# Attention's pairs written out; expert groups of 256 and of 128 rows, and search steps numbered through

**Profile.** The page is one execution under the profiler, slowest core; times in us unless marked ns, Lnnn a source line. Parts: engine busy times, 40 slices in busy tenths (PEclk is TensorE's granted clock), DMA queues, the critical chain, the costliest instruction groups (busy, mean ns, idle before and its releaser), DMA issues. The chain is left out here.

```text
span 1972.3 us, 38372 instructions
## 1 busy us (share of the span) xinstructions
PE 1823.6 (92%) x12324; PEld 1270.2 (64%) x12324; DVE 1414.0 (72%) x4191; ACT 748.1 (38%) x1800; POOL 1012.6 (51%) x709
## 2 busy tenths in 40 slices
PE   6887689999999999999999999999639999999997
PEld 3444356666666666666666666666428888888886
DVE  7888826777777787777876777777647677655654
ACT  5666523333323333333333233333214434444443
POOL 0000047677777777777767777777412222344443
PEclk8778789999999999999999999999869999999999
DMA  8999730001000000001000000000055555676662
GB/s 345 409 393 390 279 104 16 30 22 32 30 27 27 29 27 30 26 29 33 27 26 30 27 27 29 27 32 15 23 173 184 192 171 195 191 242 227 204 213 72
DMA packets 135249, 226.98 MB, mean 115 GB/s; under 512 B 35454, under 2 KB 103815, under 8 KB 135022
## 3 DMA queue, kind: packets, MB, share of 16 engines
q1 hardware_dynamic: 118862, 203.90, 29.8%
q0 software_dynamic: 14928, 20.88, 3.2%
q10 hardware_dynamic: 1360, 1.00, 0.2%
HBM read 180.53 MB, written 37.28 MB: 110 GB/s over the span
## 5 line engine op out<-in xcount | busy, mean ns | idle before, releaser
L953 POOL TENSOR_TENSOR att_swapped<-att_swapped,att_sin_t 128x784 f32<-128x784 f32 x192 | 355.7, 1852 | 410.2 <-ACT att_swapped L863 409.4
L961 POOL TENSOR_TENSOR att_rot<-att_rot,att_swapped 128x784 f32<-128x784 f32 x192 | 355.5, 1852 | 70.1 <-DVE att_rot L1039 64.7
L666 PE MATMUL pj<-att_x,att_wqk 128*128 128x392 f32 x768 | 298.8, 512 | 9.9 <-DMA att_sin_t<-in_c_sin 9.9
L863 ACT ACTIVATE att_swapped<-pj 128x784 f32<-128x784 f32 x192 | 158.0, 823 | 374.0 <-PE pj L674 295.7
L1714 POOL DMA_INDIRECT out<-ffn_y,ffn_token x112 | 113.8, 1016 | 282.8 <-DVE ffn_y L1466 262.7
L736 PEld LDWEIGHTS s_bank<-att_rot 64*128 64x128 f32 (+1 forms) x3072 | 211.5, 162 | 60.2 <-issue 12.3
L1685 ACT ACTIVATE ffn_hid<-ffn_h,ffn_b 128x256 f32<-128x256 f32 x336 | 134.9, 474 | 280.7 <-PE ffn_h L1597 279.4
L1610 PE MATMUL ffn_o<-ffn_w,ffn_hid 128*128 128x192 f32 x1344 | 229.2, 327 | 0.0
L1049 DVE TENSOR_TENSOR att_sm<-s_bank,att_mask 128x528 f32<-128x528 f32 x192 | 135.8, 707 | 121.5 <-PE s_bank L736 116.5
L1610 PEld LDWEIGHTS ffn_o<-ffn_w,ffn_hid 128*128 128x128 f32 x1344 | 217.0, 190 | 0.6 <-issue 0.3
L1039 DVE TENSOR_TENSOR att_rot<-pj,att_cos_t 128x784 f32<-128x784 f32 x192 | 186.1, 969 | 42.5 <-ACT att_swapped L863 36.7
(11 more groups left out here) (167 smaller groups left out, 2757.8 us busy)
## 6 DMA issues: line engine op xcount, KB each, us to landing
tok_patches<-in_patches SPq DMA_DIRECT2D x98, 768.0 KB, 8.8
ffn_w<-in_w SPq DMA_DIRECT2D x112, 576.0 KB, 4.8
att_x<-xT SPq DMA_DIRECT2D x32, 392.0 KB, 2.8
ffn_rows<-dispatched SPq DMA_DIRECT2D x56, 196.0 KB, 2.7
h_rows<-tok_hs SPq DMA_DIRECT2D x98, 96.5 KB, 8.3
att_hres<-h_rows SPq DMA_DIRECT2D x32, 193.0 KB
ffn_b<-in_b SPq DMA_DIRECT2D x56, 96.0 KB, 5.3
ffn_fix_rows<-dispatched SPq DMA_DIRECT2D x24, 196.0 KB, 2.5
```

The lines of the kernel that those rows point to most:

```text
L666: ins = pe.matmul(out(side), lhs(side, slice(0, 128), 1 - side, side), rhs(side, slice(0, 128), 1 - side, side), start=first, stop=not first)
L863: act.activation(swapped[:, n % 2].rearrange("p t i n -> p t (i n)"), pj[QK_SLOT[n]][:, ::-1, 0:2 * N], ACT.Copy).then_inc(qk_swapped, 1)
L953: pool.tensor_tensor(swapped[:, n % 2], swapped[:, n % 2], sin_t[:, n % 2].unsqueeze(2).broadcast_to([128, 2, 2, N]), ALU.mult).then_inc(q ...
L961: pool.tensor_tensor(dst, dst, swapped[:, n % 2], ALU.add).then_inc(qk_rotated, 1)
```

**Timings so far.**

| | before |
|---|---|
| time, median of 3 runs | 1974.2 us (1973.91 to 1977.31) |
| profiled execution | 1974.09 us, its span 1972.3 us |
| TensorE matmul, busy | 1823.6 us (92%), 12324 instructions |
| VectorE, busy | 1414.0 us (72%) |
| GpSimd, busy | 1012.6 us (51%) |
| ScalarE, busy | 748.1 us (38%) |
| 400 to 800 us (attention) | TensorE 394.00 of 400.00 us, granted clock 1.00, DMA share 0.09 |
| 1590 to 1650 us (experts, search) | TensorE 56.58 of 60.00 us |
| 1700 to 1900 us (experts, late) | TensorE 200.00 of 200.00 us, VectorE 123.50, DMA share 0.70, 223 GB/s |
| last instruction of the plan (VectorE) | starts at 1447.07 us, takes 0.36 us |
| a small instruction of the plan (1x56) | 0.18 to 0.20 us |
| DMA share after it | 0.43 in 1450 to 1452 us, 0.00 in 1452 to 1456 us |
| first load of the experts stage | issued at 1457.77 us |

**Reference program.**

```python
h = tok(x)                                        # (64, 196, 192)
h = h + attn(layernorm(h))                        # 6 heads, decay mask, group norm, gate
xf = layernorm(h).reshape(-1, 192)                # N = 12544, E = 8
probs = softmax(xf @ switch_w + switch_b)
prob_max, routes = max(probs), argmax(probs)
sort_idx = lexsort((-prob_max, routes))           # rank within the expert
keep = rank < capacity                            # capacity = 1.25 * N / E = 1960
hid = gelu(buf[e] @ w1[e] + b1[e])                # 192 -> 768
o = hid @ w2[e] + b2[e]                           # 768 -> 192
out = h + where(keep, o[routes, rank], xf) * prob_max
```

**Patch.** The 28 looped pairs of attention are written out on all engines. The 56 groups of 256 rows become 48 groups of 256 and 9 of 128; the plan gets the part that places the odd halves and, where more than 48 whole groups are needed, the whole ones that are left over, in two halves each. The search takes two numbered probes in every group; one number (PSTEPS + 1) makes the tables for ties and has no count. With 12 rounds in place of 14, every group of the last six rounds mends one of the first 24 (four in a round in place of three).

```diff
-NG = (TOKENS + E * (G - 1)) // G
 SLOTS = 4
-NG += -NG % SLOTS
+TILES = (TOKENS + E * 127) // 128
+WHOLE = TILES // 2 // SLOTS * SLOTS - SLOTS * (TILES // 2 % SLOTS == 0)
+SINGLE = TILES - 2 * WHOLE
+NG = WHOLE + SINGLE
 ROW = D + 4
 EMPTY = 16384.0
 PSTEPS = 28
 ISTEPS = 14
-TRIES = 2 * SLOTS - 1
-PROUNDS = PSTEPS // TRIES
-EARLY = PROUNDS + ISTEPS // TRIES
-ROUNDS_OF_GROUPS = NG // SLOTS
+PROBES = PSTEPS + 2 + ISTEPS
+EARLY = -(-(PROBES // 2 + 1) // SLOTS)
+ROUNDS_OF_GROUPS = WHOLE // SLOTS
...
+def plan_singles(dve, chain, plan, over, below, groups):
+
+    NK, kept, ng, number = plan.NK, plan.kept, plan.ng, plan.number
+    odd, odd_cum, odd_row = plan.odd, plan.odd_cum, plan.odd_row
+    s_at, s_e, s_row, s_one = plan.s_at, plan.s_e, plan.s_row, plan.s_one
+    wide = [1, SINGLE, E]
+    chain.link(dve.tensor_scalar(kept[:], kept[:], 128.0, None, ALU.add))
+    chain.link(dve.tensor_tensor(over, kept[:].unsqueeze(2).broadcast_to([1, E, NK]), plan.sizes[:], ALU.is_gt))
+    chain.link(dve.tensor_reduce(odd[:], over, AX.X, ALU.add))
+    chain.link(dve.tensor_tensor(odd[:], odd[:], ng[:], ALU.subtract))
+    chain.link(dve.tensor_tensor(below, plan.upto[:], odd[:].unsqueeze(1).broadcast_to([1, E, E]), ALU.mult))
+    chain.link(dve.tensor_reduce(odd_cum[:], below, AX.X, ALU.add))
+    chain.link(dve.scalar_tensor_tensor(out=odd_row[:], in0=ng[:], scalar=float(G), in1=plan.region[:],
+                                        op0=ALU.mult, op1=ALU.add))
+
+    chain.link(dve.tensor_scalar(plan.spill[:], plan.cum[:, E - 1:E], -float(WHOLE), 0.0, ALU.add, ALU.max))
+    chain.link(dve.scalar_tensor_tensor(out=s_at[:], in0=plan.spill[:].broadcast_to([1, SINGLE]), scalar=-2.0,
+                                        in1=plan.single[:, 0], op0=ALU.mult, op1=ALU.add))
+    chain.link(dve.tensor_tensor(s_one[:], s_at[:].unsqueeze(2).broadcast_to(wide),
+                                 odd_cum[:].unsqueeze(1).broadcast_to(wide), ALU.is_ge))
+    chain.link(dve.tensor_reduce(s_e[:], s_one[:], AX.X, ALU.add))
+    chain.link(dve.tensor_tensor(s_one[:], s_e[:].unsqueeze(2).broadcast_to(wide),
+                                 number[:, 0:E].unsqueeze(1).broadcast_to(wide), ALU.is_equal))
+    chain.link(dve.tensor_tensor(s_one[:], s_one[:], odd_row[:].unsqueeze(1).broadcast_to(wide), ALU.mult))
+    chain.link(dve.tensor_reduce(s_row[:], s_one[:], AX.X, ALU.add))
+    chain.link(dve.tensor_scalar(plan.s_past[:], s_e[:], float(E), float(E * REGION), ALU.is_ge, ALU.mult))
+    chain.link(dve.tensor_tensor(s_row[:], s_row[:], plan.s_past[:], ALU.add))
+
+    half, g_e, g_row = plan.valid[:, WHOLE:], plan.g_e[:, WHOLE:], plan.g_row[:, WHOLE:]
+    chain.link(dve.tensor_tensor(g_row, g_row, plan.single[:, 1], ALU.add))
+    chain.link(dve.tensor_tensor(g_row, g_row, s_row[:], ALU.subtract))
+    chain.link(dve.tensor_tensor(g_row, g_row, half, ALU.mult))
+    chain.link(dve.scalar_tensor_tensor(out=s_row[:], in0=g_row, scalar=1.0 / G, in1=s_row[:], op0=ALU.mult, op1=ALU.add))
+    chain.link(dve.tensor_tensor(g_e, g_e, s_e[:], ALU.subtract))
+    chain.link(dve.tensor_tensor(g_e, g_e, half, ALU.mult))
+    chain.link(dve.scalar_tensor_tensor(out=s_e[:], in0=g_e, scalar=1.0 / G, in1=s_e[:], op0=ALU.mult, op1=ALU.add))
+    chain.link(dve.tensor_copy(groups[:, WHOLE:, 1], s_row[:]))
+    chain.link(dve.tensor_scalar(groups[:, WHOLE:, 0], s_e[:], float(E - 1), None, ALU.min))
...
-            for r in range(2):
-                for par in range(2):
-                    pair(r, par)
-            with pe.Fori(2, PAIRS // 2) as r:
+            for r in range(PAIRS // 2):
                 for par in range(2):
                     pair(r, par)
...
+            for i, s in singles:
+                free_slot(i, s)
+                load(i * S + s, s)
+                load_limit(i * S + s, s)
...
+            def start_probe(q):
+
+                if q < PSTEPS:
+                    try_limit(q, 0)
+                elif q == PSTEPS:
+                    fold_hits(dve.tensor_tensor(hit[:], prob, limit[:, :, 0:1].broadcast_to(wide), ALU.is_gt))
+                elif PSTEPS + 1 < q < PROBES:
+                    try_limit(q - 2, 1)
+
+            def end_probe(q):
+
+                if q < PSTEPS:
+                    judge(q, 0)
+                elif q == PSTEPS:
+                    sum_hits(PSTEPS)
+                    chain.link(dve.tensor_scalar(short[:], hits[:], -1.0, float(CAP), ALU.mult, ALU.add))
+                elif q == PSTEPS + 1:
+                    chain.link(dve.tensor_tensor(unlike[:], prob, limit[:, :, 0:1].broadcast_to(wide), ALU.not_equal))
+                    chain.link(dve.scalar_tensor_tensor(out=late[:], in0=unlike[:], scalar=2 * EMPTY,
+                                                        in1=tid[:].unsqueeze(1).broadcast_to(wide), op0=ALU.mult, op1=ALU.add))
+                elif q < PROBES:
+                    judge(q - 2, 1)
+                    if q == PROBES - 1:
+                        dve.nop().then_inc(limits_ready, 1)
+
+            def early_group(i, s):
 
                 number_tokens(i, s)
-                k = i * TRIES + 2 * s
-                if s:
-                    judge(k - 1, phase)
-                try_limit(k, phase)
-                judge(k, phase)
-                if s + 1 < S:
-                    try_limit(k + 1, phase)
-                elif phase == 1:
-                    dve.nop().then_inc(limits_ready, 1)
+                q = 2 * (i * S + s)
+                if q:
+                    end_probe(q - 1)
+                start_probe(q)
+                end_probe(q)
+                start_probe(q + 1)
                 combine(i, s, lambda t: rows[:, s, t, D + 2:D + 3], lambda t: rows[:, s, t, 0:D])
...
+                n = tiles(i) * 128
                 for m in range(FM):
...
-                    pe.matmul(h_out(m), w1[:, s, m * 128:(m + 1) * 128], xfT[:, s, 1 - m % 2], start=(m < 4),
+                    pe.matmul(h_out(m)[:, 0:n], w1[:, s, m * 128:(m + 1) * 128], xfT[:, s, 1 - m % 2, 0:n], start=(m < 4),
...
-                for t in range(T):
+                for t in range(tiles(i)):
                     for m in range(FM):
...
-                        ins = pe.matmul(o_bank[s % 2][:, t * D:(t + 1) * D], hid[:, s, m, t * 128:(t + 1) * 128],
+                        ins = pe.matmul(o_bank[(i * S + s) % 2][:, t * D:(t + 1) * D], hid[:, s, m, t * 128:(t + 1) * 128],
...
-            def count_hits(n):
-
-
-                pe.wait_ge(counted, n + 1)
+            def count_hits(q):
+
+                if q == PSTEPS + 1 or q >= PROBES:
+                    return
+                pe.wait_ge(counted, q + 1 if q <= PSTEPS else q)
...
                 up(i, s)
                 turn_next(i, s)
-                count_hits(i * TRIES + (2 * s + phase))
+                count_hits(2 * (i * S + s))
                 down(i, s)
-                if s + 1 < S:
-                    count_hits(i * TRIES + (2 * s + 1 + phase))
+                count_hits(2 * (i * S + s) + 1)
```

More of the change, by code:

```diff
@@ L99, in constants @@
     NK = -(-TOKENS // G)
+    single = np.arange(SINGLE, dtype=f)
     fill = np.zeros((128, 2 * ROW), f)
@@ L114, in constants @@
         "c_fill": fill,
-        "c_sizes": np.broadcast_to(np.arange(NK, dtype=f) * G, (E, NK)).reshape(1, -1).copy(),
+        "c_sizes": np.broadcast_to(np.arange(NK, dtype=f) * G + 128, (E, NK)).reshape(1, -1).copy(),
         "c_upto": np.tril(np.ones((E, E), f)).reshape(1, -1),
-        "c_group": np.arange(NG, dtype=f).reshape(1, -1),
+        "c_group": np.concatenate([np.arange(WHOLE, dtype=f), WHOLE + single // 2]).reshape(1, -1),
+        "c_single": np.stack([single, single % 2 * 128]).astype(f).reshape(1, -1),
     }
@@ L469, in __init__ @@
         self.valid = sb("valid", [1, NG])
+        self.single = sb("single", [1, 2, SINGLE])
+        self.odd, self.odd_cum = sb("odd", [1, E]), sb("odd_cum", [1, E])
+        self.odd_row, self.spill = sb("odd_row", [1, E]), sb("spill", [1, 1])
+        self.s_at, self.s_e = sb("s_at", [1, SINGLE]), sb("s_e", [1, SINGLE])
+        self.s_row, self.s_past = sb("s_row", [1, SINGLE]), sb("s_past", [1, SINGLE])
+        self.s_one = sb("s_one", [1, SINGLE, E])
         self.ends = sb("ends", [1, E + 1], I32)
@@ L473, in __init__ @@
                       (self.upto[:].rearrange("p x y -> p (x y)"), a["c_upto"]), (self.number[:], a["c_group"]),
+                      (self.single[:].rearrange("p x y -> p (x y)"), a["c_single"]),
                       (self.fill[:].rearrange("p x y -> p (x y)"), a["c_fill"]))
@@ L643, in _ @@
             load_x(2, 0)
-            with sp.Fori(1, PAIRS // 2 - 1) as r:
+            for r in range(1, PAIRS // 2 - 1):
                 for par in range(2):
@@ L1271, in _ @@
             scratch.append(rot[0:1, 0, 0].rearrange("p t i n -> p (t i n)"))
[L1272 to L1278, removed]
+            over = scratch[0][:, 0:E * plan.NK].rearrange("p (e k) -> p e k", e=E)
```

(80 more changed lines are left out.)

22 lines of the change are left out of this document (13 added, 9 removed).

**Forecast.** TensorE was taken to bound attention and experts. The sum was 1974.2 - 21.6 (group mix) - 3.4 (tie wait) - 1.9 (end) + 1 (probes) + 3 (plan) - 4 (pairs) = 1947.3 us; predicted 1947 us, range 1937 to 1957.

**Effect.** The kernel now needs 1.9% less time.

The kernel after takes 1938.12 us (median of 4 runs, 1936.79 to 1939.05) against 1974.06 us of the kernel before, run beside it: a ratio of 0.9813, interval 0.98 to 0.9825, or 35.9 us less. The forecast was 1947 us.

A forecast was written before the change was run, and what follows sets the result against it.

The forecast's parts named there:

- The main reason: Attention and experts: TensorE bounds both stages, so work taken off it in the experts comes off the end.
- Eight groups fewer give 68.6 us: Experts: dropping eight of 56 groups of 256 rows, 8.57 us each, gives back 68.6 us.
- A group of 128 rows was put at 5.2 us: Late experts: 3.2 us up to the second product, weight loads unshrunk, and 1.95 us for it; nine cost 47 us.
- No wait for the weights of small groups: Late experts: weights don't shrink, but DMA is busy about 0.70 and four slots run ahead, so no wait expected.
- The wait of 3.4 us at the tie tables goes: Search in the experts: TensorE's single wait, 3.4 us, goes, since one probe number is left without a count.
- An eighth probe in each early round adds 1 us: Early rounds of the experts: an eighth probe in each adds about 1 us.
- The longer plan costs 3 us of its 6: Plan before the experts: 25 more small VectorE instructions, about 6 us, only about 3 us on the path.
- Written-out pairs give 4 us: Attention: 28 pairs written out instead of looped, at 0.1 to 0.3 us each, give 4 us.
- The feared cost of fetching straight code: Attention, 28 pairs: TensorE waiting 1.6 us a pair would lose 45 us, ending at 1992 us; chance of slower 0.05.
- A shorter end gives 1.9 us: Last group of the experts: one scatter instead of two and halved combining take 1.9 us less.

**Why the prediction was right, and where its sizes were off.**

The kernel was forecast at 1947 us (1937 to 1957). It took 1938.1 us, near the lower end, 35.9 us less than before, where 26.9 us less were expected. The main reason held. The main cause is the mix of groups: with the 56 groups of 256 rows put back and all else left as changed, the kernel took 1968.4 us, 30 us more than the changed one (28 us if each is set against the kernel before that was run beside it). Late in the experts stage TensorE is busy all the time (200 of 200 us), and eight groups of 8.57 us against nine of 4.53 us come off its end.

- **Eight groups fewer give 68.6 us.** Right: a group of 256 rows takes 8.57 us in both traces.
- **A group of 128 rows was put at 5.2 us, 3.2 us of it up to the second product. This is the term that was mis-sized.** It takes 4.53 us, of which 2.58 us come before the second product and 1.95 us are the second product. The estimate left the weight loads their full time. The trace shows them hidden: one load is recorded as 190 ns beside matmuls of 256 columns and as 192 ns beside those of 128, yet twelve of them take 1.47 us beside twelve matmuls that start within 1.43 us (2.68 us with 256 columns). The loads overlap each other, so their lengths must not be added up. Nine times 0.67 us are 6.0 of the 9.0 us that were missing.
- The Trainium skill, in "TensorE: Matmul & The Clock Gate", section "LDWEIGHTS (loading the stationary operand)", puts a weight load at its columns divided by 1.2 in ns, 107 ns for 128 columns. The 116 ns from one load's start to the next in the trace are near that; the 192 ns for which one load is recorded are not. The same page, in "Step-by-step: what each phase is for", says that TensorE pulls the next weight load ahead while a matmul runs. The trace agrees: the matmuls start 119 ns apart, with a load beside each.
- **No wait for the weights of small groups, since DMA is busy 0.70 and four slots run ahead.** Right for nine groups, but the reason was incomplete. With sixteen more such groups TensorE held 4.53 us for the nine and then 5.23 us in the mean. SyncE took 5.21 us in the mean to issue the six loads of one, never waiting for a slot, while the DMA engines were busy 0.78. What carried the nine is the lead of the four slots over an issuing engine that is slower than TensorE, and it had nothing left over: with only the loops put back TensorE waited 0.7 us at the ninth.
- **The wait of 3.4 us at the tie tables goes.** Wrong in the wait, near in the size by luck. 1.6 us of the wait stays: TensorE works on while VectorE makes the tables, but the next try needs them. What was not seen is the clock. In the kernel before, the granted clock fell to 0.51 for 3.4 us while TensorE waited, and the twelve matmuls behind the wait took 4.12 us in place of 2.81. In the kernel after it did not fall. So the step with the tables gave 3.2 us (13.88 against 10.69), only 1.8 of them from the wait itself. With the old search put back alone the wait is 3.4 us again, the clock fell again, and the first 25 groups take 3.3 us more.
- **An eighth probe in each early round adds 1 us.** Wrong: it adds nothing. A count costs TensorE about 0.17 us (steps of 8.91 against 8.74 us), but both kernels have the same 86 count matmuls; the search runs in other groups, not more often. Over the 24 steps behind the first experts step the two kernels differ by 3.2 us (217.94 against 214.73), which is the step with the tables alone.
- **The longer plan costs 3 us of its 6.** Wrong: it costs nothing that the traces show. The experts begin 4.94 us after GpSimd's last scatter has landed, in both kernels and in five more traces, and the plan ends inside that. The prediction took the quiet of the DMA queues near 1451 us for the gate, but the stage closed only at 1456.6 us. With 7.4 us more of VectorE work behind the plan the experts began 5.0 us later: over 2 us had been spare. This is the other 3 of the 9.0 us.
- **Written-out pairs give 4 us.** Right in size: 35.83 us a pair against 35.98 us, and 3.0 to 4.6 us over the 31 steps from pair to pair (1110.3 us with loops in two traces, 1105.7 to 1107.4 us written out in six). With the loop TensorE waits 0.14 us longer a pair for VectorE; why is open. The feared cost of fetching straight code did not appear: the two instruction queues moved 2.28 MB in place of 1.18 MB, and in the traced waits of TensorE from 400 to 1000 us only the one for VectorE stands. The Trainium skill, in "Runtime: NRT & Kernel Launch", section "Instruction fetch mechanics", says that straight code is fetched ahead by the sequencer itself, its cost mostly hidden, and that a taken branch can stall the fetch. The first agrees with the trace; of the second no run here shows more than the 0.3 us of one pass of two pairs, and none shows that this is the fetch.
- **A shorter end gives 1.9 us.** About right: the rest of the experts stage gained 30.27 us, and 68.6 us less nine times 4.53 us are 27.8 us, so 2.4 us are left for the end.

Not in the forecast at all: the first experts step got 1.1 us longer (8.84 against 7.70 us), since TensorE came to full clock 7.4 us behind its first transposes and not 5.1 us.

**What to carry to other kernels.**

Where TensorE is the engine without room, padding of groups is time at full price: count the rows worked on, and cut the last groups finer while the weight loads still hide behind the matmuls. A price for loads comes from the distance of their starts, not from the length of one. A finer group moves the same weights with the same number of transfers, so look at how long the issuing engine takes for one group; if that is above TensorE's time, only as many fine groups are free as the slots run ahead. Before pricing an addition at a stage's end, find what closes the stage: here 6 us more of VectorE work lay behind the landing of another engine's scatters. And read the granted clock behind a long wait of TensorE: the step with the 3.4 us wait was 5.0 us longer than an ordinary one.

**What was not expected of the hardware.**

A weight load of a 128x128 float32 block is recorded as 190 to 192 ns whatever runs beside it, but loads overlap each other: they start 211 ns apart beside matmuls of 256 columns ((2.51 - 0.19) / 11) and 116 ns apart beside those of 128 columns. TensorE's granted clock fell from 1.00 to 0.5 for 3.4 us during or just behind the wait of 3.4 us for the tie tables in both traces that have it, and in none of the six where that wait is 1.6 us; behind a wait of 2.1 to 2.3 us in attention it fell in four of eight traces. SyncE's issue of six loads and their register reads takes 5.06 us in the pass shown, of which six issues of 0.33 to 0.62 us are less than half. The experts begin 4.94 us after the last indirect scatter of attention has landed, in all seven traces without added work, with the DMA queues at a share of 0.00 from 1452 us on in the kernel before, 4.6 us ahead of that; what fills that time stays open.
